# Turning the first normalised rows by block transposes and a trip through HBM, with new orders of all engines

## The diff under test

The first normalised rows are no longer turned by TensorE. VectorE transposes the 32x32 blocks of `xhat` into a new buffer `flat` (`flat_blocks`), SyncE writes that to HBM and fetches it back into `xraw` (`send_flat`, `fetch_flat`), ScalarE makes the high part from there (`rows_hi`), and GpSimd the low part (`rows_lo`). The second rows are still turned by products. The orders of all engines and of SyncE's queue, the PSUM banks of the units, and some offsets are new: the first layer norm runs a step earlier, the last two products of `down` run a step later, the mix and projection of a group's first graph a step earlier. `bv_wide` moves into memory that is used later.

```diff
-UNITS = [("mix", 0, -1, 3), ("nt", 0, -2, 0), ("nt", 1, -2, 1), ("qk", 2, 0, 2), ("qk", 3, 0, 0),
-         ("up", 0, -2, 1), ("proj", 0, -1, 3), ("up", 1, -2, 2), ("v", 1, 0, 0), ("up", 2, -2, 1),
-         ("mix", 1, -1, 3), ("up", 3, -2, 2), ("up", 4, -2, 0), ("proj", 1, -1, 3), ("up", 5, -2, 1),
-         ("up", 6, -2, 2), ("mix", 2, -1, 3), ("up", 7, -2, 0), ("proj", 2, -1, 3), ("xt", 0, 1, 1),
-         ("xt", 1, 1, 2), ("down", 0, -2, 0), ("mix", 3, -1, 3), ("down", 1, -2, 1), ("down", 2, -2, 2),
-         ("proj", 3, -1, 3), ("qk", 0, 1, 0), ("down", 3, -2, 1), ("v", 0, 1, 2), ("qk", 1, 1, 0)]
+UNITS = [("v", 0, 0, 0), ("nt", 0, -2, 1), ("nt", 1, -2, 2), ("down", 2, -3, 0), ("down", 3, -3, 1),
+         ("mix", 1, -1, 3), ("up", 0, -2, 2), ("up", 1, -2, 0), ("up", 2, -2, 1), ("proj", 1, -1, 3),
+         ("up", 3, -2, 2), ("up", 4, -2, 0), ("mix", 2, -1, 3), ("v", 1, 0, 1), ("up", 5, -2, 2),
+         ("up", 6, -2, 0), ("proj", 2, -1, 3), ("up", 7, -2, 1), ("mix", 3, -1, 3), ("qk", 0, 1, 2),
+         ("proj", 3, -1, 3), ("down", 0, -2, 0), ("qk", 1, 1, 1), ("down", 1, -2, 2), ("mix", 0, 0, 3),
+         ("qk", 2, 1, 0), ("qk", 3, 1, 1), ("proj", 0, 0, 3)]
 PLACE = {(kind, i): at for at, (kind, i, _, _) in enumerate(UNITS)}
-PER_GROUP = {"down": GB, "v": 2, "qk": 4, "up": FC, "xt": DC, "nt": DC, "mix": GB, "proj": GB}
-FIRST, EARLY, LATE = -2, 4, 2
+PER_GROUP = {"down": GB, "v": 2, "qk": 4, "up": FC, "nt": DC, "mix": GB, "proj": GB}
+FIRST, EARLY, LATE = -2, 6, 2
...
-        bv_wide = sb("bv_wide", [P, DC, P])
...
+        bv_wide = late_memory[:, FC * D:FC * D + DC * P].rearrange("p (c a) -> p c a", c=DC)
+        xraw = sb("xraw", [P, GB * D])
+        flat = sb("flat", [P, RPB, GB * DC, HD])
...
+            def send_flat(step, off):
+                if not step.has(off):
+                    return
+
+                sp.wait_ge(flat_ready, step.through(off, 1, 0))
+                sp.dma_start(moved_flat.rearrange("i k j n -> (i k) (j n)"),
+                             flat[:, :, :, :].rearrange("p j m t -> p (j m t)")).then_inc(flat_sent, 16)
+
+            def fetch_flat(step, off):
+                if not step.has(off):
+                    return
+
+                sp.wait_ge(flat_sent, step.through(off, 1, 0, 16))
+                for j in range(RPB):
+                    sp.dma_start(xraw[j * HD:(j + 1) * HD, :].rearrange("p (i n) -> p i n", i=RPB),
+                                 moved_flat[:, :, j, :].rearrange("i k n -> k i n")).then_inc(flat_landed, 16)
...
             def body(step):
-                fetch_blocks(step, -1, 1)
                 send_blocks(step, -1, 2)
-                load_adj(step, 2)
+                send_flat(step, 1)
                 fetch_blocks(step, -1, 2)
                 send_blocks(step, -1, 3)
+                fetch_flat(step, 1)
+                load_x(step, 2)
                 fetch_blocks(step, -1, 3)
-                store(step, -2, 0)
+                store(step, -3, 0)
+                store(step, -3, 1)
+                store(step, -3, 2)
                 send_blocks(step, 0, 0)
-                store(step, -2, 1)
                 fetch_blocks(step, 0, 0)
-                store(step, -2, 2)
+                load_adj(step, 2)
                 send_blocks(step, 0, 1)
-                store(step, -2, 3)
-                load_x(step, 2)
+                store(step, -3, 3)
+                fetch_blocks(step, 0, 1)
...
-                mix(step, -1, 0)
-                flip(step, -2, "nt", 0)
-                flip(step, -2, "nt", 1)
-                query_key(step, 0, 2)
-                query_key(step, 0, 3)
+                values(step, 0, 0)
+                flip(step, -2, 0)
+                flip(step, -2, 1)
+                score(step, 0, 0)
+                down(step, -3, 2)
+                down(step, -3, 3)
+                score(step, 0, 1)
+                mix(step, -1, 1)
                 up(step, -2, 0)
-                project_out(step, -1, 0)
                 up(step, -2, 1)
-                values(step, 0, 1)
-                score(step, 0, 0)
                 up(step, -2, 2)
-                mix(step, -1, 1)
+                project_out(step, -1, 1)
                 up(step, -2, 3)
                 up(step, -2, 4)
-                project_out(step, -1, 1)
+                mix(step, -1, 2)
+                values(step, 0, 1)
                 up(step, -2, 5)
                 up(step, -2, 6)
-                mix(step, -1, 2)
-                score(step, 0, 1)
+                project_out(step, -1, 2)
+                score(step, 0, 2)
                 up(step, -2, 7)
-                project_out(step, -1, 2)
-                flip(step, 1, "xt", 0)
-                flip(step, 1, "xt", 1)
-                down(step, -2, 0)
-                score(step, 0, 2)
                 mix(step, -1, 3)
-                down(step, -2, 1)
-                down(step, -2, 2)
-                project_out(step, -1, 3)
                 query_key(step, 1, 0)
                 score(step, 0, 3)
-                down(step, -2, 3)
-                values(step, 1, 0)
+                project_out(step, -1, 3)
+                down(step, -2, 0)
                 query_key(step, 1, 1)
+                down(step, -2, 1)
+                mix(step, 0, 0)
+                query_key(step, 1, 2)
+                query_key(step, 1, 3)
+                project_out(step, 0, 0)
...
+            def rows_hi(step, off, c):
+                if not step.has(off):
+                    return
+                if c == 0:
 
                     need(act, full["qk"], step.through(off - 1, 4, 3))
                     need(act, full["v"], step.through(off - 1, 2, 1))
-                if c == 0 and kind == "nt":
+                act.wait_ge(flat_landed, step.through(off, 1, 0, LAND))
+                act.activation(xt_hi[:, c, :].rearrange("p (b i t) -> p b i t", b=GB, i=RPB),
+                               xraw[:, :].rearrange("p (i b c t) -> p b i c t", i=RPB, b=GB, c=DC)[:, :, :, c, :],
+                               ACT.Copy).then_inc(hi_taken["xt"], 1)
...
-                query_key_copy(step, 0, 1)
-                attn_hi(step, -1, 0)
-                flip_hi(step, -2, "nt", 0)
-                flip_hi(step, -2, "nt", 1)
+                query_key_copy(step, 0, 3)
+                norm1(step, 1, 3)
+                values_copy(step, 0, 0)
+                flip_hi(step, -2, 0)
+                flip_hi(step, -2, 1)
+                exponential(step, -1, 3, 0)
                 exponential(step, -1, 3, 1)
-                query_key_copy(step, 0, 2)
-                exponential(step, -1, 3, 0)
-                query_key_copy(step, 0, 3)
+                exponential(step, 0, 0, 0)
+                attn_hi(step, -1, 1)
+                exponential(step, 0, 0, 1)
                 gelu(step, -2, 0)
                 hidden_hi(step, -2, 0)
                 gelu(step, -2, 1)
                 hidden_hi(step, -2, 1)
-                values_copy(step, 0, 1)
                 gelu(step, -2, 2)
-                attn_hi(step, -1, 1)
-                norm1(step, 1, 0)
-                norm1(step, 1, 1)
+                hidden_hi(step, -2, 2)
                 gelu(step, -2, 3)
-                norm1(step, 1, 2)
+                hidden_hi(step, -2, 3)
+                attn_hi(step, -1, 2)
                 gelu(step, -2, 4)
-                hidden_hi(step, -2, 2)
-                norm1(step, 1, 3)
-                hidden_hi(step, -2, 3)
+                rows_hi(step, 1, 0)
                 hidden_hi(step, -2, 4)
                 gelu(step, -2, 5)
+                hidden_hi(step, -2, 5)
+                values_copy(step, 0, 1)
+                rows_hi(step, 1, 1)
                 gelu(step, -2, 6)
-                attn_hi(step, -1, 2)
-                hidden_hi(step, -2, 5)
                 hidden_hi(step, -2, 6)
                 gelu(step, -2, 7)
+                attn_hi(step, -1, 3)
                 hidden_hi(step, -2, 7)
-                flip_hi(step, 1, "xt", 0)
-                exponential(step, 0, 0, 1)
-                flip_hi(step, 1, "xt", 1)
-                exponential(step, 0, 0, 0)
-                attn_hi(step, -1, 3)
+                exponential(step, 0, 1, 1)
                 exponential(step, 0, 1, 0)
-                exponential(step, 0, 1, 1)
                 query_key_copy(step, 1, 0)
+                exponential(step, 0, 2, 0)
                 exponential(step, 0, 2, 1)
-                exponential(step, 0, 2, 0)
+                query_key_copy(step, 1, 1)
+                norm1(step, 2, 0)
                 norm2(step, -1, 0)
+                attn_hi(step, 0, 0)
                 norm2(step, -1, 1)
+                norm1(step, 2, 1)
                 norm2(step, -1, 2)
+                norm1(step, 2, 2)
+                query_key_copy(step, 1, 2)
                 norm2(step, -1, 3)
-                values_copy(step, 1, 0)
...
+            def flat_blocks(step, off):
+                if not step.has(off):
```

(140 more changed lines are left out.)

## The computation

```python
nx = _ln(x, ln1_g, ln1_b)                       # x: (128, 128, 256)
q, k, v = heads(nx @ wq + bq), heads(nx @ wk + bk), heads(nx @ wv + bv)
bias = jnp.where(adj > 0, 0.1 * adj * adj, -jnp.inf)[:, None]
attn = jax.nn.softmax(jnp.einsum('bhqd,bhkd->bhqk', q, k) / np.sqrt(HD) + bias, axis=-1)
out = jnp.einsum('bhqk,bhkd->bhqd', attn, v)    # back to (b, s, 256)
x1 = x + (out @ wo + bo)
n2 = _ln(x1, ln2_g, ln2_b)
return x1 + gelu(n2 @ w1 + b1, approximate=False) @ w2 + b2    # w1: 256 x 1024
```

## Baseline

| what | value |
|---|---|
| median of 3 runs | 1406.34 us |
| profiled execution, its time and its span | 1403.53 us, 1401.6 us |
| busy: TensorE, VectorE, ScalarE, GpSimd | 97%, 85%, 81%, 40% |
| DMA: share of 16 engines' span, moved | 39.8%, 180.17 MB |
| chain that ended last, by engine | TensorE 91%, ScalarE 5%, VectorE 2% |
| `flip` of both kinds (L483) on that chain | 4% of the span |
| `xt_lo` subtraction on VectorE (L917), one of two per step | 681 ns |
| `xt_hi` copy on ScalarE (L646), one of two per step | 580 ns |

### Its profile

How to read it: one execution, slowest core, us unless ns; L and a number is a source line. 1 busy time by engine, 2 the same in 40 slices (tenths; PEclk the granted TensorE clock), 3 DMA queues, 4 the chain that set the end, 5 groups by cost and what they waited for, 6 DMA issues and landing times.

```text
span 1401.6 us, 34084 instructions
## 1 busy us (share of the span) xinstructions
PE 1357.0 (97%) x11612; PEld 1167.6 (83%) x11612; DVE 1188.8 (85%) x2002; ACT 1135.6 (81%) x3336; POOL 558.4 (40%) x553
## 2 busy tenths in 40 slices
PE   8679999999999999999999999999999999999997
PEld 7568888888888888888888888888888888888876
DVE  4888898888898888898888889888889888889862
ACT  3678889888888888888988888988888888888753
POOL 3353334544333454333545333454333345433320
PEclk8789999999999999999999999999999999999999
DMA  4434333444333444333444433343443344433330
GB/s 150 132 125 143 130 117 122 154 134 144 127 117 125 139 142 142 120 127 121 137 149 131 135 130 118 122 153 127 145 132 110 126 146 142 142 120 121 103 116 23
DMA packets 147257, 180.17 MB, mean 129 GB/s; under 512 B 13584, under 2 KB 130576, under 8 KB 147216
## 3 DMA queue, kind: packets, MB, share of 16 engines
q1 hardware_dynamic: 147216, 179.63, 39.8%
HBM read 95.69 MB, written 83.89 MB: 128 GB/s over the span
## 4 chain that ended last, share of the span: by engine, by line
PE 91%; ACT 5%; DVE 2%; issue 1%; POOL 0%; DMA 0%; SPq 0%; ACTq 0%; DVEq 0%; POOLq 0%
PE work L378 27%; PE work L380 25%; PE work L379 25%; PE area L436 6%; PE work L483 4%; PE work L457 4%; ACT qk_all L656 2%; ACT soft L613 1%; DVE soft L842 0%; ACT late_memory L680 0%; ACT late_memory L691 0%; PE work L385 0%; DMA wa_raw<-in_L_gnn_wq 0%; DVE wa_raw L854 0%; DVE soft L818 0%
## 5 line engine op out<-in xcount | busy, mean ns | idle before, releaser
L613 ACT ACTIVATE soft<-soft,nmax 128x128 f32<-128x128 f32 x1024 | 396.9, 395 | 4.7 <-DVE nmax L826 4.4
L1018 POOL TENSOR_TENSOR ve<-mv,eps 128x4 f32<-128x4 f32 x64 | 13.0, 203 | 771.9 <-DVE mv L891 664.6
L378 PE MATMUL work<-w_hi,hid_parts 128*128 128x256 f32 x1024 | 295.4, 288 | 1.4 <-ACT late_memory L691 1.1
L380 PE MATMUL work<-w_hi,hid_parts 128*128 128x256 f32 x1024 | 286.0, 279 | 0.0
L379 PE MATMUL work<-w_lo,hid_parts 128*128 128x256 f32 x1024 | 285.9, 279 | 0.0
L927 DVE TENSOR_TENSOR hid_parts<-late_memory,hid_parts 128x512 fp32r<-128x512 f32 x256 | 225.2, 882 | 21.8 <-ACT hid_parts L701 21.6
L691 ACT ACTIVATE late_memory<-work,b_col 128x512 f32<-128x512 f32 x256 | 171.9, 683 | 69.6 <-PE work L380 53.3
L378 PE MATMUL work<-nt_hi,w_hi 128*128 128x512 f32 x512 | 211.8, 414 | 3.9 <-DVE nt_lo L917 3.9
L378 PEld LDWEIGHTS work<-w_hi,hid_parts 128*128 128x128 f32 x1024 | 191.9, 187 | 12.0 <-DVE xt_lo L917 5.8
L379 PE MATMUL work<-nt_lo,w_hi 128*128 128x512 f32 x512 | 201.4, 393 | 0.0
L380 PE MATMUL work<-nt_hi,w_lo 128*128 128x512 f32 x512 | 200.5, 392 | 0.0
(11 more groups left out here) (95 smaller groups left out, 3075.7 us busy)
## 6 DMA issues: line engine op xcount, KB each, us to landing
moved_blocks<-wa_raw SPq DMA_DIRECT2D x128, 512.0 KB, 2.7
probt<-moved_blocks SPq DMA_DIRECT2D x512, 128.0 KB, 2.9
xin<-in_x SPq DMA_DIRECT2D x32, 512.0 KB, 3.9
out<-res SPq DMA_DIRECT2D x128, 128.0 KB, 2.1
adj_in<-in_adj SPq DMA_DIRECT2D x32, 256.0 KB, 2.9
res<-in_L_gnn_w SPq DMA_DIRECT2D x1, 1024.0 KB, 9.9
late_memory<-in_L_gnn_w SPq DMA_DIRECT2D x1, 1024.0 KB, 12.4
wa_raw<-in_L_gnn_wq SPq DMA_DIRECT2D x1, 256.0 KB, 3.9
```

The costliest lines, as they stand in the source:

```text
L378: pe.matmul(o, lhs_hi, rhs_hi, start=first, stop=False)
L380: return pe.matmul(o, lhs_lo, rhs_hi, start=False, stop=last)
L613: a = act.activation(soft[:, b % 2, h, :], soft[:, b % 2, h, :], ACT.Exp, bias=nmax[:, b % 2, h:h + 1], accum_out=rsum[:, b % 2, h:h + 1])
```

## Timing with the edit

Faster: a run takes 1.8% less time than it did.

The kernel after takes 1379.46 us (median of 4 runs, 1378.46 to 1381.99) against 1406.44 us before: a ratio of 0.9816, 95% interval 0.9805 to 0.9828, or 27.0 us less. The profiled executions took 1403.53 us before and 1381.99 us after.

A forecast was written before the change was run, and what follows sets the result against it. TensorE was taken to set the pace, busy 41.72 of 42 us, so time off it is won if no other engine makes it wait. Sum: 1406 - 28 (products) + 9 (start) = 1387 us, range 1374 to 1410.

The forecast's parts named there:

- The products: TensorE, each of 32 steps: eight products turning the first normalised rows go, 0.87 us a step on the chain, 28 us.
- The new orders, called an open point with a few small waits: All engines: new orders uncertain; some small TensorE waits, in sum a few us, lie in the range.
- The start: Start of run: unfilled HBM trip, send queued behind large weight load; first product 5 to 14 us late, say 9.
- VectorE at 91%: Steady steps of about 40.8 us: VectorE some 91% busy, part of the strongest way to slower; slower had chance 0.15.
- Block transpose and subtractions are even: VectorE, each step: loses two subtractions of 0.68 us, gains one block transpose of about 1.24 us.
- The fear that SyncE's queue would hold a fetch back: SyncE's fixed order: waiting send or store delays fetches; TensorE waits 1.5 us a step, 1433 us (1 us: 1418); slower 0.15.

## Looking back

### Why the prediction was right, and which of its terms were off

The direction was right and the time lay in the range: 1387 us forecast, 1379.5 measured, 27 us faster where 19 were forecast. The main cause is the one given. TensorE sets the step, and eight of its products left it; the new orders kept other engines from making it wait instead, for with the same change of path in the old orders the kernel took 1402.8 us. In the profiles a step fell from 41.65 to 40.55 us, 30.6 us in 28 steps, against a start that is 15.1 us longer. Eight products of the same form, put back into the new kernel with nothing reading them, lengthened each step from 40.55 to 41.31 us and brought the kernel from 1379.5 to 1404.5 us. That this is the time of before (ratio 0.9997, interval 0.9985 to 1.0009) is chance: that kernel has a start 14.1 us longer than before, and its shorter steps and its shorter end make up for it.

The terms were less right than their sum, and two of their errors cancelled by luck: the start cost 6.1 us more than the 9 forecast, and the end, which the sum left out, gave back 5.9.

- **The products, forecast at 0.87 us a step and 28 us in all, from the length of one turn on the chain of waits.** About right. In the kernel before, the turn of the first rows takes 0.79 us from its start to that of the next unit (a unit is the group of products that fills one PSUM bank). Put back as dead weight, eight products took 0.85 us where they stood, and the step grew by 0.75 us, since another stretch of products ran 0.10 us faster, for a reason that stays open.
- **A wait of TensorE that the sum left out.** A step shrank by 1.09 us, more than the products. In each step before, TensorE waited 0.28 us (7.3 us in 26 steps) for ScalarE to copy a query product out of the PSUM bank that the turn of the second rows was to fill. After, it waits for nothing. With 0.75 or 0.79 for the products that makes 1.03 to 1.07 of the 1.09 us. This wait was also gone with the block transpose and the trip through HBM alone, in the old orders, so it went with the two units that had shared three banks with the rest, and doesn't need the new orders. The Trainium skill (Perfetto Trace Analysis, Optimizing Tensor Performance) advises to rotate independent groups of products through different banks so that emptying one overlaps the next group. The traces agree, and show the price where it fails: with the new orders and the first rows turned by products in the bank just filled by the value product, TensorE waited 1.5 us a step (37.3 us in 25 steps) and the kernel took 1446.95 us.
- **The new orders, called an open point with a few small waits.** They are worth most of the net gain once the trip is there. With the trip alone in the old orders the step was 41.05 us, with a new wait of 0.40 us a step for the low part of the attention's output, the start 17.0 us longer than before, and the kernel took 1402.8 us, almost what it took before. The new orders take that wait away and shorten the end. With the new orders and the first rows still turned by products it took 1414.0 us. That form has two more units in the banks and waits 0.37 us a step for the rows' low part, so it isn't the best that the new orders could do without the trip; how much they are worth by themselves stays open.
- **The start, forecast 5 to 14 us longer, say 9.** It is 15.1 us longer (the second rows of the second group are turned at 146.45 us in place of 131.37), above the range given for it. The mechanism was right: the first trip is exposed, and its write queues behind the weights. The first product starts at 28.96 us instead of 13.90. With the first group alone turned by products the steady part began 10.9 us sooner and the kernel took 1369.7 us. With the two large weights loaded after the first trip, the first write landed in 2.6 us in place of 8.7 and the kernel took 1376.3 us. The granted clock may count too: TensorE idles from 9.3 to 29 us and starts at 0.50, where the kernel before had 0.66 from 10 to 20 us and 1.00 from 20 to 30. What that costs wasn't separated.
- **The end, not forecast.** It is 5.9 us shorter. With the new orders and no trip it was 4 us shorter, and with the trip in the old orders it was as long as before (104.3 us). So most of it belongs to the orders.
- **VectorE at 91% as the danger.** It was at 36.32 of 42 us, 86%. Block transpose and subtractions are even, as forecast; what fell are VectorE's waits inside its instructions, told below. The fear that SyncE's queue would hold a fetch back didn't come true: no wait of TensorE for a transfer shows between 162 and 1254 us.

### What to carry to other kernels

Where one engine is busy nearly all the time, count what leaves its queue, and look for its small regular waits as well: a unit that goes also frees a turn of a PSUM bank. A round trip through HBM on the way to the products cost nothing in the steady state here and nearly its full length at the start, where nothing fills it. Letting the first group take the short way was worth 9.7 us, and loading what is needed later after the first trip 3.1 us. Look at moved work and new orders together: the trip alone shortened each step by 0.60 us and lost it again at the start (1402.8 us), and the better of two forms of the new orders without the trip was slower (1414.0 us), against 1404.7 us for the kernel before measured beside them.

### What the runs showed of the hardware

Some of VectorE's instructions with two operands in SBUF took much longer while GpSimd worked through one of its own. The timeline of the kernel before:

```profile
726.32 2.40 POOL L1064 TENSOR_TENSOR res<-x,b_rows 128x1024 f32<-128x1024 f32 x1
726.88 2.39 DVE L927 TENSOR_TENSOR hid_parts<-late_memory,hid_parts 128x512 fp32r<-128x512 f32 x1
```

The subtraction, whose median is 683 ns, ends at 729.27, 0.55 us after GpSimd's addition ends at 728.72. The Trainium skill (SBUF — State Buffer, SBUF: two separate sides) says that a VectorE instruction with two inputs in SBUF and a GpSimd instruction that reads SBUF need the same pair of ports, an exclusive lock, held by whichever starts first for its whole instruction. The trace agrees, in both directions. In the kernel after, GpSimd is the one that comes second:

```profile
722.18 1.23 DVE L871 TENSOR_TENSOR soft<-soft,rinv 128x1024 f32<-128x1024 f32 x1
722.49 3.19 POOL L1094 TENSOR_TENSOR x<-xin,bo_rows 128x1024 f32<-128x1024 f32 x1 [0.17 <-POOL res L1110]
```

The same addition has a median of 2.42 us in the kernel before.

The mean of VectorE's subtraction fell from 882 to 763 ns, that of the normalisation from 1418 to 1241 ns, together (256 x 0.119 + 128 x 0.177) 53 us of VectorE's time, although GpSimd had gained 82.5 us of subtractions. This belongs to the new orders: with them and no trip the means were 685 and 1220 ns, with the trip in the old orders 886 and 1433 ns. VectorE's busy time as a whole fell from 1188.8 to 1138.2 us. As VectorE doesn't set the step, that made room and no time.
